# An attention layer's value matmuls in three slots of a group, each key block's columns at once, instead of five pieces in five slots

## The chip, the cores and the metric

The kernel runs on one core of a Trainium2 chip. The metric is the time of one execution on the device in microseconds (us). A core has a matmul engine (TensorE, PE in the profile, with its weight loads as PEld), VectorE (DVE), ScalarE (ACT), GpSimd (POOL) and SyncE (SP), which here only starts DMAs. Each engine works through its own list of instructions in the order in which it is written; semaphores tie the lists together.

## The reference

A transformer layer on x of shape (8, 512, 128): causal attention with 16 heads of 8 channels and rotary positions, a residual, a layer norm, then a linear layer whose input and weight are rounded to a 6-bit format in blocks of 32, a residual and a second layer norm.

```python
q = _apply_rope(proj(wq, bq), cos, sin); k = _apply_rope(proj(wk, bk), cos, sin); v = proj(wv, bv)
att = jnp.einsum('bhtd,bhsd->bhts', q, k) * (1.0 / np.sqrt(D))
att = jax.nn.softmax(jnp.where(causal[None, None], att, NEG_BIG), axis=-1)
y = jnp.einsum('bhts,bhsd->bhtd', att, v)
x = _layernorm(x + project(y))
x = _layernorm(x + mx_linear(x))      # blocks of 32, scale = max |.| / 7.5, rounded to a grid
```

## The kernel before

A block b is one of the 8 sequences of the batch: 512 tokens, 4 tiles of 128. Its 16 heads go in 4 groups g of 4 heads. A group is worked in 10 slots k; in each slot every engine does one bank (128 x 512 numbers) of the softmax:

- `score_unit` (PE, L625 to L631) makes scores of the group two groups ahead, with the causal mask added by two more matmuls, into one of three banks `max_ps`; `row_maxima` (DVE, L1140) reduces them to row maxima. PE may write a bank again once DVE is through with it.
- `softmax_bank` (PE, L649) makes the transposed scores of this group minus the row maxima, into one of two banks `exp_ps`; `exponentials` (ACT, L951) takes their exponential into `prob`. PE may write a bank again once the exponential before last is done.
- `mask` (POOL, L1510), once per two slots, sets the part of `prob` above the diagonal to zero.

The slots of a group hold the four key blocks j so: slots 0 to 3 one head's key block 0 each (512 query columns), slots 4 to 7 key blocks 3 and 1, slots 8 and 9 key block 2.

`value_part` (PE, L670) multiplies the values with the probabilities of the group *before*: for key block j, for query columns from tile `lo` to tile `hi`, it issues one float32 matmul for each of the 4 heads, 32 rows of output each, side by side in `val_ps`. All pieces of a group add up in that bank. The table `VALUES_AT` says in which slot of a group which pieces (j, lo, hi) are issued, always behind that slot's `score_unit` and `softmax_bank`. A piece waits for POOL's masks of its key block; the last one tells ACT that `prob` and, after groups 2 and 3, `val_ps` may be taken:

```python
pe.wait_ge(masked, 5 * (NG * b + g) + (2, 4, 5, 4)[j])
...
if j == 2:
    last.then_inc(val_full, 1)
```

Between the slots, other tables place the rest of the layer: `MISC` on PE (projections of q, k for two blocks on, L585; v rows, output projection and linear rows, L592; transposes, L578; the turn of the row maxima, L702), `ACT_AT`, `DVE_AT` and `POOL_AT` on the others. Those that matter here: the q projection in slot (0, 0) and k's in (1, 4), whose results ACT swaps in halves (L923, `k_swap` at (1, 4) and (1, 6)) and DVE rotates (L1119, `k_cos` at (1, 7)); the turn of row maxima at (0, 3), (1, 5), (2, 2) and (3, 1); and the rounding of the block before: ACT's `half_ulp` (L962, `mag`) at (2, 7), then on POOL `step_down` (L562), three masks, and the rounding steps L566, L570 and L556, then PE's transpose of the rounded rows at (3, 6) (L578) and, after ACT's copy, the linear rows at (3, 8) (L592). In the text, slot (g, k) means slot k of group g.

Of the kernel before, what the change touches and what calls it, by code (L numbers as in the profile page):

```python
# [50 lines left out]
def build_layer(nc, x, xT_in, proj_wT, ffn_w, bias_cols, bias_rows, tables, picks, out):  # L51
# [17 lines left out]
    with ExitStack() as ctx:  # L69
# [197 lines left out]
        def stacked_before(which, f):  # L267

            if which == 1 or is_at(f, 0, 1):
# [18 lines left out]
                  "over_scales": (2, 3), "k_rest": (2, 4), "k_lo": (3, 1), "step_down": (2, 4), "round_add": (2, 9), "round_sub": (2, 9),  # L288
                  "dequantize": (2, 9), "bias2": (3, 2)}

        VALUES_AT = ({0: [(0, 0, 2)], 2: [(0, 2, 4)], 3: [(1, 1, 3)], 4: [(1, 3, 4), (3, 3, 4)], 6: [(2, 2, 4)]},
# [3 lines left out]
        FRONT = ["q", "k"]  # L295
        LAST = ["xd_last", "linear_last"]
        BACK = ["y_back", "project", "xd"]
# [276 lines left out]
        def _(pe):  # L574
# [59 lines left out]
            def softmax_bank(b, g, k, par):  # L634

                n = NG * SLOTS * b + SLOTS * g + k
                if k == 0:
                    pe.wait_ge(maxrow_in, 32 * (NG * b + g + 1))
                if not (is_at(b, 0) and g == 0 and k < 2):
                    pe.wait_ge(exp_done, n - 1)  # L640
                if k < 4:
                    parts = [(k, 0, 0)]
                elif k < 8:
                    parts = [(k - 4, 3, 0), (k - 4, 1, P)]
                else:
                    parts = [(k - 8, 2, 0), (k - 6, 2, 2 * P)]
                for c, j, at in parts:
                    p, s = head(g, c)
                    last = nc.tensor.matmul(exp_ps[k % 2][:, at:at + T - j * P],  # L649
                                            ks[par][half(s), p, j * P:(j + 1) * P],  # L650
                                            qs[par][half(s), p, j * P:T], start=True, stop=True)
                last.then_inc(exp_full, 1)
# [150 lines left out]
            def body(b, par):  # L803
# [3 lines left out]
                for g in range(NG):  # L807
                    for k in range(SLOTS):
# [7 lines left out]
                        if not ahead:  # L816
                            softmax_bank(b, g, k, par)
                        if k in VALUES_AT[g] and not (first and g == 0):
                            for j, lo, hi in VALUES_AT[g][k]:
                                if g == 0:  # L820
# [884 lines left out]
```

## Time and profile before

| | |
|---|---|
| median of 3 runs | 377.45 us (375.8 to 380.52) |
| the profiled execution | 376.36 us, span 374.6 us |
| busy share of the span | PE 89%, DVE 87%, ACT 72%, POOL 64% |
| value matmuls (L670) in the trace | 1488 |

Times within the trace are counted from the start of the span. The trace shows a float32 matmul as two instructions (two passes). A row of the timeline stands for one instruction or a run of equal ones (xN); what stands in brackets at its end is how long the engine had been idle before it and what ended that. In the chain, each line is released by the one above it.

### The profile page before, as it was taken

To read this page: it belongs to the slowest core of one execution; us is meant where nothing else is said; L and a number is where in the kernel's file an instruction comes from. 1 tells how busy PE (TensorE), PEld (TensorE's weight loads), DVE (VectorE), ACT (ScalarE), POOL (GpSimd) and SP (SyncE) were. 2 spreads that over 40 slices of the span, in tenths; PEclk is the share of its full clock that TensorE was granted. 3 is DMA by queue.
4 is the path that set the end of the run, shared out by engine and by line. 5 is a ranking of instruction groups with operands and counts; after the bars stand their busy time and mean duration, and the time that the engine had idled before them with its cause. 6 is when DMAs were issued, how large, how long until landed. Compare 5 with 4: busy or idle time off the path is not lost.

```text
span 374.6 us, 9735 instructions
## 1 busy us (share of the span) xinstructions
PE 334.4 (89%) x3650; PEld 174.9 (47%) x3650; DVE 324.6 (87%) x827; ACT 270.9 (72%) x528; POOL 240.1 (64%) x321
## 2 busy tenths in 40 slices
PE   5789869889999999998999899989999999988753
PEld 1236324445555455554455545554555455533422
DVE  4885686988999999999999999899999999994775
ACT  3581666678887899778977888698878777868321
POOL 4383374545789668956996789686985475465321
PEclk9895588999999999999999999999999999999985
DMA  7350593066123814182417540653146200020100
GB/s 254 137 152 7 198 170 113 4 167 122 35 83 113 157 21 143 51 192 47 144 31 172 88 142 15 180 97 109 38 133 128 59 4 3 4 58 2 31 0 28
DMA packets 27331, 33.99 MB, mean 91 GB/s; under 512 B 3120, under 2 KB 24336, under 8 KB 25936
## 3 DMA queue, kind: packets, MB, share of 16 engines
q1 hardware_dynamic: 26276, 32.25, 34.3%
q10 hardware_dynamic: 1008, 1.12, 0.9%
q8 instruction: 29, 0.48, 0.6%
q14 instruction: 18, 0.15, 0.1%
HBM read 18.15 MB, written 14.68 MB: 88 GB/s over the span
## 4 chain that ended last, share of the span: by engine, by line
DVE 33%; PE 29%; POOL 15%; ACT 11%; issue 8%; DMA 4%; POOLq 0%; ACTq 0%
DVE rowmax L1140 19%; PE val_ps L670 6%; ACT prob L951 6%; PE max_ps L625 5%; POOL prob L1510 5%; PE exp_ps L649 3%; PE misc L585 3%; PE misc L592 3%; DVE stats L1190 2%; POOL rnd L570 2%; POOL rot_b L528 2%; POOL rnd L566 2%; POOL rnd L556 2%; DMA prob<-picks 2%; PE max_ps L629 1%
## 5 line engine op out<-in xcount | busy, mean ns | idle before, releaser
L1140 DVE TENSOR_REDUCE rowmax<-max_ps 128x1 f32<-128x384 f32 (+2 forms) x448 | 212.3, 526 | 23.4 <-PE max_ps L631 22.5
L951 ACT ACTIVATE prob<-exp_ps 128x512 f32<-128x512 f32 x320 | 182.4, 594 | 44.4 <-PE exp_ps L649 42.1
L625 PE MATMUL max_ps<-ks,qs 64*128 64x384 bf16 (+3 forms) x512 | 118.3, 309 | 13.3 <-DVE rowmax L1140 10.7
L649 PE MATMUL exp_ps<-qs,ks 64*128 64x128 bf16 (+3 forms) x512 | 123.6, 306 | 3.6 <-ACT prob L951 3.5
L1510 POOL TENSOR_SCALAR_AFFINE_SELECT prob<-prob 128x512 f32<-128x512 f32 (+1 forms) x160 | 88.4, 565 | 55.4 <-ACT prob L951 55.2
L670 PE MATMUL val_ps<-prob,val 128*32 128x256 f32 (+1 forms) x1488 | 99.7, 355 | 0.0
L629 PE MATMUL max_ps<-causal_bf,sides_bf 64*128 64x256 bf16 (+1 forms) x320 | 79.4, 255 | 0.0
L625 PEld LDWEIGHTS max_ps<-ks,qs 64*128 64x128 bf16 x512 | 35.0, 95 | 88.6 <-issue 51.3
L631 PE MATMUL max_ps<-causal_bf,sides_bf 64*128 64x128 bf16 (+1 forms) x320 | 66.0, 210 | 0.0
L670 PEld LDWEIGHTS val_ps<-prob,val 128*32 128x32 f32 x1488 | 31.3, 108 | 22.8 <-issue 16.5
L649 PEld LDWEIGHTS exp_ps<-qs,ks 64*128 64x128 bf16 x512 | 34.2, 94 | 12.8 <-ACT prob L951 5.3
L631 PEld LDWEIGHTS max_ps<-causal_bf,sides_bf 64*128 64x128 bf16 x320 | 30.6, 97 | 12.2 <-issue 1.1
L629 PEld LDWEIGHTS max_ps<-causal_bf,sides_bf 64*128 64x128 bf16 x320 | 30.6, 97 | 7.1 <-issue 1.3
L923 ACT ACTIVATE rot_b<-misc,bcol 64x512 f32<-64x512 f32 x32 | 21.8, 682 | 12.1 <-PE misc L585 11.7
L968 ACT ACTIVATE x<-x,nmr,rstd 128x128 f32<-128x128 f32 x48 | 23.8, 496 | 6.1 <-DVE nmr L1203 6.0
L585 PE MATMUL misc<-xT,wT 128*128 128x512 f32 x32 | 19.6, 702 | 3.6 <-DMA bcol<-bias_cols 1.7
L543 POOL TENSOR_TENSOR part<-rot_b,part 128x512 bf16<-128x512 f32 x14 | 16.2, 1158 | 9.5 <-ACT part L936 9.5
L528 POOL TENSOR_TENSOR rot_b<-rot_b,tab 128x512 f32<-128x512 f32 x14 | 17.8, 1273 | 4.3 <-ACT rot_b L923 4.3
L533 POOL TENSOR_TENSOR rot_a<-rot_a,rot_b 128x512 f32<-128x512 f32 x14 | 17.8, 1269 | 1.2 <-POOL rot_b L528 0.3
L1523 POOL TENSOR_TENSOR vpe<-mv,eps 128x4 f32<-128x4 f32 x14 | 2.8, 202 | 24.5 <-DVE mv L1197 24.5
L538 POOL TENSOR_TENSOR rot_b<-rot_a,part 128x512 f32<-128x512 f32 x14 | 16.2, 1157 | 1.0 <-ACT part L932 1.0
L1525 POOL TENSOR_TENSOR rstd<-vpe,half 128x4 f32<-128x4 f32 x14 | 14.3, 1021 | 1.1
(164 smaller groups left out, 407.8 us busy)
## 6 DMA issues: line engine op xcount, KB each, us to landing
qs<-q_parts SPq DMA_DIRECT2D x14, 384.0 KB
ks<-k_parts SPq DMA_DIRECT2D x14, 384.0 KB, 6.3
q_parts<-part SPq DMA_DIRECT2D x8, 384.0 KB, 2.6
k_parts<-part SPq DMA_DIRECT2D x8, 384.0 KB, 2.6
q_parts<-part SPq DMA_DIRECT2D x8, 256.0 KB, 3.0
k_parts<-part SPq DMA_DIRECT2D x8, 256.0 KB, 2.9
x_res<-x SPq DMA_DIRECT2D x8, 256.0 KB, 3.3
xT<-xT SPq DMA_DIRECT2D x7, 256.0 KB, 2.8
```

Of the source, the lines that this page charges most:

```text
L528: eng.tensor_tensor(rot_b[:, which, :], rot_b[:, which, :], sin, ALU.mult).then_inc(sine_done, 1)
L585: nc.tensor.matmul(use.ps[:, :], wT[:, w, :], xT[par][:, :], start=True, stop=True)\
L625: nc.tensor.matmul(bank[:, at:at + width], qs[par][half(s), p, i * P:width], ks[par][half(s), p, 0:width], start=at == 0, stop=False, skip ...
L629: nc.tensor.matmul(diagonal, sides_bf[rows, 0, :], causal_bf[rows, 0, 0:w, :], start=False, stop=False, skip_group_check=True)
L631: nc.tensor.matmul(diagonal[:, :, 64:P], sides_bf[rows, 1, :], causal_bf[rows, 1, 0:w, 64:P], start=False, stop=True, skip_group_check=Tru ...
L649: last = nc.tensor.matmul(exp_ps[k % 2][:, at:at + T - j * P], ks[par][half(s), p, j * P:(j + 1) * P], qs[par][half(s), p, j * P:T], start ...
L670: last = nc.tensor.matmul(val_ps[32 * c:32 * c + VW, at:at + width], value_columns(par, j, g, c), pr, start=starts, stop=j == 2 and g in ( ...
L923: last = nc.scalar.activation(rot_b[to:to + 64, which, :], use.ps[at:at + 64, :], ACT.Identity, bias=bcol[at:at + 64, which:which + 1])
L951: nc.scalar.activation(prob[g % 2][:, k, :], exp_ps[k % 2][:, :], ACT.Exp, scale=EXP_SCALE).then_inc(exp_done, 1)
L968: one = nc.scalar.activation(h[:, i, :], h[:, i, :], ACT.Identity, bias=nmr[:, which, i:i + 1], scale=rstd[:, which, i:i + 1])
L1140: return V.tensor_reduce(to, scores, X, ALU.max)
L1510: G.affine_select(out=at, in_=at, compare_op=ALU.is_ge, fill=0.0, base=0, pattern=pattern, channel_multiplier=-1).then_inc(masked, 1)
```

## The change

Of the five pieces per group, those of key block 0 (columns of tiles 0 and 1, then 2 and 3) become one of 512 columns, those of key block 1 (tiles 1 and 2, then 3) one of 384, and key block 3 (128 columns) moves to the slot of key block 2 (256 columns). The four rows of the table are for the groups 0 to 3 in which the pieces are issued.

```diff
-        VALUES_AT = ({0: [(0, 0, 2)], 2: [(0, 2, 4)], 3: [(1, 1, 3)], 4: [(1, 3, 4), (3, 3, 4)], 6: [(2, 2, 4)]},
-                     {5: [(0, 0, 2)], 6: [(0, 2, 4)], 7: [(1, 1, 3)], 8: [(1, 3, 4), (3, 3, 4)], 9: [(2, 2, 4)]},
-                     {1: [(0, 0, 2)], 2: [(0, 2, 4)], 3: [(1, 1, 3)], 5: [(1, 3, 4), (3, 3, 4)], 7: [(2, 2, 4)]},
-                     {0: [(0, 0, 2)], 1: [(0, 2, 4)], 2: [(1, 1, 3)], 4: [(1, 3, 4), (3, 3, 4)], 5: [(2, 2, 4)]})
+        VALUES_AT = ({0: [(0, 0, 4)], 3: [(1, 1, 4)], 6: [(3, 3, 4), (2, 2, 4)]},
+                     {5: [(0, 0, 4)], 7: [(1, 1, 4)], 9: [(3, 3, 4), (2, 2, 4)]},
+                     {1: [(0, 0, 4)], 3: [(1, 1, 4)], 6: [(3, 3, 4), (2, 2, 4)]},
+                     {0: [(0, 0, 4)], 2: [(1, 1, 4)], 4: [(3, 3, 4), (2, 2, 4)]})
```

The order on PE changes, that on the other engines does not. On PE at the start of block 3, slot (0, 0) with its value piece (L670) and the q projection (L585), then the first score matmul of slot 1; before:

```order
L625 MATMUL max_ps0<-ks1,qs1 128x512
L629 MATMUL max_ps0<-causal_bf,sides_bf 128x128
L631 MATMUL max_ps0<-causal_bf,sides_bf 128x64
L649 MATMUL exp_ps0<-qs1,ks1 128x512
L670 MATMUL val_ps<-prob1,val0 32x256 x4
L585 MATMUL misc0<-xT1,wT 128x512
L625 MATMUL max_ps1<-ks1,qs1 128x512
```

On PE at the same place with the change:

```order
L625 MATMUL max_ps0<-ks1,qs1 128x512
L629 MATMUL max_ps0<-causal_bf,sides_bf 128x128
L631 MATMUL max_ps0<-causal_bf,sides_bf 128x64
L649 MATMUL exp_ps0<-qs1,ks1 128x512
L670 MATMUL val_ps<-prob1,val0 32x512 x4
L585 MATMUL misc0<-xT1,wT 128x512
L625 MATMUL max_ps1<-ks1,qs1 128x512
```

The four matmuls of the piece have 512 columns instead of 256, in front of the projection and the scores.

On PE in group 2 of block 3, from slot 1's value piece to slot 4's first score matmul, with the turn of the row maxima (L702); before:

```order
L670 MATMUL val_ps<-prob1,val1 32x256 x4
L625 MATMUL max_ps2<-ks0,qs0 128x512
L629 MATMUL max_ps2<-causal_bf,sides_bf 128x128
L631 MATMUL max_ps2<-causal_bf,sides_bf 128x64
L649 MATMUL exp_ps0<-qs1,ks1 128x512
L670 MATMUL val_ps<-prob1,val1 32x256 x4
L702 MATMUL misc1<-ident_bf,rowmax 32x128
L625 MATMUL max_ps0<-ks0,qs0 128x512
L629 MATMUL max_ps0<-causal_bf,sides_bf 128x128
L631 MATMUL max_ps0<-causal_bf,sides_bf 128x64
L649 MATMUL exp_ps1<-qs1,ks1 128x512
L670 MATMUL val_ps<-prob1,val1 32x256 x4
```

On PE at the same place with the change:

```order
L670 MATMUL val_ps<-prob1,val1 32x512 x4
L625 MATMUL max_ps2<-ks0,qs0 128x512
L629 MATMUL max_ps2<-causal_bf,sides_bf 128x128
L631 MATMUL max_ps2<-causal_bf,sides_bf 128x64
L649 MATMUL exp_ps0<-qs1,ks1 128x512
L702 MATMUL misc1<-ident_bf,rowmax 32x128
L625 MATMUL max_ps0<-ks0,qs0 128x512
L629 MATMUL max_ps0<-causal_bf,sides_bf 128x128
L631 MATMUL max_ps0<-causal_bf,sides_bf 128x64
L649 MATMUL exp_ps1<-qs1,ks1 128x512
L670 MATMUL val_ps<-prob1,val1 32x384 x4
```

Three pieces of 256 columns in slots 1, 2 and 3 have become one of 512 and one of 384 in slots 1 and 3; the turn of the maxima stands without a piece ahead of it.

On PE later in the same group, from slot 6's exponent matmuls (L649) over slot 7; before:

```order
L649 MATMUL exp_ps0<-qs1,ks1 128x128
L649 MATMUL exp_ps0<-qs1,ks1 128x384
L625 MATMUL max_ps1<-ks0,qs0 128x384
L625 MATMUL max_ps1<-ks0,qs0 128x128
L629 MATMUL max_ps1<-causal_bf,sides_bf 128x256
L631 MATMUL max_ps1<-causal_bf,sides_bf 128x2x64
L649 MATMUL exp_ps1<-qs1,ks1 128x128
L649 MATMUL exp_ps1<-qs1,ks1 128x384
L670 MATMUL val_ps<-prob1,val1 32x256 x4
```

On PE at the same place with the change:

```order
L649 MATMUL exp_ps0<-qs1,ks1 128x128
L649 MATMUL exp_ps0<-qs1,ks1 128x384
L670 MATMUL val_ps<-prob1,val1 32x128 x4
L670 MATMUL val_ps<-prob1,val1 32x256 x4
L625 MATMUL max_ps1<-ks0,qs0 128x384
L625 MATMUL max_ps1<-ks0,qs0 128x128
L629 MATMUL max_ps1<-causal_bf,sides_bf 128x256
L631 MATMUL max_ps1<-causal_bf,sides_bf 128x2x64
L649 MATMUL exp_ps1<-qs1,ks1 128x128
L649 MATMUL exp_ps1<-qs1,ks1 128x384
```

The group's last piece, now with key block 3, has moved from behind slot 7's matmuls to ahead of them.

## Rows read from the trace of the kernel before

**Rows 1.** The page, parts 1 (busy time) and 4 (chain).

```profile
PE 334.4 (89%) x3650; PEld 174.9 (47%) x3650; DVE 324.6 (87%) x827; ACT 270.9 (72%) x528; POOL 240.1 (64%) x321
...
DVE 33%; PE 29%; POOL 15%; ACT 11%; issue 8%; DMA 4%; POOLq 0%; ACTq 0%
```

**Rows 2.** Windows, one block: us, then PE, PEld, DVE, ACT, POOL busy, clock, DMA.

```profile
140.67:179.94 39.27, 37.43 (x450) 20.28 (x452) 37.13 (x98) 32.72 (x65) 30.85 (x40) 1.00 0.41 104
```

**Rows 3.** Timeline of DVE, its four waits in one block.

```profile
144.71 0.69 DVE L1140 TENSOR_REDUCE rowmax<-max_ps 128x1 f32<-128x512 f32 x1 [0.32 <-PE max_ps L631]
...
157.45 0.75 DVE L1140 TENSOR_REDUCE rowmax<-max_ps 128x1 f32<-128x384 f32 x2 [0.48 <-PE max_ps L631]
...
162.62 0.69 DVE L1140 TENSOR_REDUCE rowmax<-max_ps 128x1 f32<-128x512 f32 x1 [0.37 <-PE max_ps L631]
...
178.34 0.76 DVE L1140 TENSOR_REDUCE rowmax<-max_ps 128x1 f32<-128x384 f32 x2 [0.30 <-PE max_ps L631]
```

**Rows 4.** Timeline of PE, one value piece and the next score.

```profile
150.56 0.64 PE L670 MATMUL val_ps<-prob,val 128*32 128x256 f32 x8
151.13 0.39 PE L625 MATMUL max_ps<-ks,qs 64*128 64x512 bf16 x1
```

**Rows 5.** Timeline of PE, two longer runs of float32 matmuls.

```profile
200.32 1.13 PE L585 MATMUL misc<-xT,wT 128*128 128x512 f32 x2
...
347.48 1.07 PE L692 MATMUL max_ps<-prob,val 128*32 128x256 f32 x16
```

**Rows 6.** Chain that ended last, in order: start, us, what.

```profile
57.33 1.01 PE val_ps L670 x8
59.28 0.65 PE val_ps L670 x8
...
148.49 0.52 ACT mag L962
...
150.30 2.19 POOL prob L1510 x3
...
156.27 0.66 PE misc L578 x4
...
158.72 1.13 PE misc L592 x8
...
160.49 0.64 PE val_ps L670 x8
...
162.62 0.69 DVE rowmax L1140
```

**Rows 7.** Timeline of PE, group 2, slots 1 to 7.

```profile
142.62 0.64 PE L670 MATMUL val_ps<-prob,val 128*32 128x256 f32 x8
...
145.17 0.33 PE L625 MATMUL max_ps<-ks,qs 64*128 64x384 bf16 x1
...
147.53 0.32 PE L649 MATMUL exp_ps<-qs,ks 64*128 64x384 bf16 x1
```

**Rows 8.** Timeline of ACT and POOL, group 2.

```profile
145.81 0.60 ACT L951 ACTIVATE prob<-exp_ps 128x512 f32<-128x512 f32 x1 [0.36 <-PE exp_ps L649]
...
149.08 1.28 POOL L562 TENSOR_TENSOR xq<-xq,mag 128x512 f32<-128x512 f32 x1 [0.33 <-ACT mag L962]
```

**Rows 9.** Timeline of ACT and DVE, group 1, from slot 6.

```profile
177.32 0.60 ACT L951 ACTIVATE prob<-exp_ps 128x512 f32<-128x512 f32 x1 [0.18 <-PE exp_ps L649]
177.95 0.68 ACT L923 ACTIVATE rot_b<-misc,bcol 64x512 f32<-64x512 f32 x1
179.01 0.74 DVE L1119 SCALAR_TENSOR_TENSOR rot_a<-misc,bcol,tab 128x512 f32<-128x512 f32 x1
```

**Rows 10.** Timeline of DVE, first slots of block 1 and of block 6.

```profile
84.48 1.89 DVE L1140 TENSOR_REDUCE rowmax<-max_ps 128x1 f32<-128x512 f32 x3 [1.03 <-PE max_ps L631]
86.94 0.76 DVE L1140 TENSOR_REDUCE rowmax<-max_ps 128x1 f32<-128x384 f32 x2 [0.57 <-PE max_ps L631]
...
279.35 1.28 DVE L1140 TENSOR_REDUCE rowmax<-max_ps 128x1 f32<-128x512 f32 x2
```

## The prediction

> **What bounds the kernel now.** I read the page first: over the whole span PE is busy for 89% and VectorE (DVE) for 87% [rows 1], so neither share says which of them sets the time, and the chain that ended last is spread over DVE, PE, GpSimd (POOL) and ScalarE (ACT) [rows 1]. Then the windows: in the middle the kernel repeats itself every 39.27 us, once per block, and three such windows in a row read the same to 0.02 us; in one, DVE works 37.13 us, so at most 2.1 us of a block can be gained from anything that keeps DVE waiting, and the granted clock is 1.00, the upper of the two levels [rows 2]. Third, DVE's timeline in one block shows where it waits: four times, each time for scores from PE, 0.32 us in group 2, 0.48 in group 3, 0.37 at the start of the next block and 0.30 in its group 1 [rows 3]. Fourth, the chain of waits through the longest stretch between them: ACT's Abs for the rounding of the block before (mag), POOL's masks and rounding steps, PE's turn of the rounded rows (L578), PE's linear rows (L592), the value piece of slot 0, and after the q projection DVE's reduction at 162.62 [rows 6]. From there DVE works without a wait for some ten microseconds, so what delays that chain delays the block.
>
> I write a slot as (group, slot).
>
> **What the change does to PE alone.** A piece of 4 heads x 256 columns starts at 150.56 and the next score starts at 151.13: it holds PE for 0.57 us [rows 4]. Sixteen matmuls of the same form in a row, that is two pieces without anything between, take 1.07 us against 0.64 for one, so 256 more columns cost 0.43 us [rows 5]. A piece of 512 should hold PE for 0.57 + 0.43 = 1.00 us, one of 384 (or 128 and 256 together) for 0.57 + 0.21 = 0.78. The two passes of a full-width f32 matmul of 512 columns take 1.13 us with their tail [rows 5], 0.49 more than the 0.64 of a 256 piece with its tail, so 0.43 to 0.49 bounds the step from 256 to 512; I take 0.43, from the same form. Per group PE then has 1.00 + 2 x 0.78 = 2.56 us of pieces in place of 5 x 0.57 = 2.85, and two slots more in which scores of neighbouring slots overlap. So PE gets shorter by at least 0.3 us a group. But the same columns now stand in front of other instructions, and PE works its list in order: the score and exponent matmuls of the next slots wait behind a longer piece. What this does to DVE, ACT and POOL is worked out place by place in one block.
>
> *(0,0): +0.43.* The piece lies between the linear rows and the q projection, on the chain: 158.72, 160.49, then the projection, then DVE at 162.62 after a wait [rows 3, 6]. It grows from 256 to 512 columns, and slot 1's scores come 0.43 us later. DVE is already waiting there (0.37), so nothing covers it. Slot 2 loses its piece, but that is behind the wait.
>
> *Group 1, slots 5 to 9: +0.1.* DVE's 0.30 wait here is for slot 7's scores [rows 3], which come some 0.3 earlier since slot 6 has no piece. But slot 6's scores and exponents come 0.43 later, behind the long piece of slot 5. ACT starts slot 6's exponential at 177.32 after waiting for PE, and right behind it the half of k that it swaps (0.68 us) [rows 9]; both move by 0.43. DVE's k rotation at 179.01 needs that swap: it ends at 177.95 + 0.68 + 0.43 = 179.06 instead of 178.63, so the rotation moves from 179.01 to about 179.1, although DVE could have been there earlier. The wait changes its place.
>
> *Group 2, slots 1 to 4: +0.2.* From the first piece (142.62) to slot 4's score (145.17) PE takes 2.55 us, with pieces of 256 in slots 1, 2 and 3 [rows 7]. After, slot 1 has 512 and slot 3 has 384, since key block 1 takes column 3 along: 1.78 us of pieces against 1.71. Two scores between them make up the rest, 0.42 each (2.55 - 1.71 = 0.84). Slot 2 has no piece now, but the matmul that turns the row maxima (L702), which lay in the tail of a piece, then needs a switch of its own; I price it like that of a piece, 0.57 - 0.43 = 0.14. So 1.78 + 0.84 + 0.14 = 2.76, and +0.2; without the switch it would be +0.1. ACT already waits 0.36 us for slot 4 [rows 8], so it gets the whole of it.
>
> *Group 2, slots 6 and 7: +0.3.* Before, 256 columns stood in slot 7 behind its exponent matmuls (147.53) [rows 7]; now 384 stand in slot 6, ahead of them. Slot 6's exponents wait for ACT to end slot 4, at 145.81 + 0.60 + 0.3 (the two delays so far) = 146.7; then the piece, and slot 7's exponent matmul starts about 147.9 instead of 147.53. ACT needs it at about 148.2 and gets it at 148.5: 0.3 more. Behind that exponential stands mag, and POOL had waited 0.33 for mag [rows 8]; from there the chain of rows 6 is without a gap to DVE. So these three delays, 0.6 together, reach PE's turn of the rounded rows and DVE at 162.62.
>
> *Group 3: nothing.* Its pieces (slots 0, 2, 4) make ACT up to 1 us late at slot 5 (0.6 from group 2 and 0.43 from slot 0), but PE waits at slot 6 for POOL's rounded rows anyway, and that wait is 0.6 longer now; slot 5's piece is gone. If the cover is not enough it costs up to 0.4 a block.
>
> Nothing moves on another engine, nor any DMA. A group has 16 matmuls for 24, each two passes in the trace, with as many weight loads fewer; these lay beside matmuls, inside the 0.57, and are counted with it.
>
> **The sum.** One block: 0.43 + 0.1 + 0.2 + 0.3 = 1.03 us. This holds for the four passages from block 1 to block 5: 4.1. The passages from 5 to 6 and 6 to 7 have no q projection, and DVE comes to slot 1 without a wait (279.35) [rows 10], which leaves the 0.6 of group 2: 1.2. Into block 1, DVE waits 1.03 behind slot 0's piece and 0.57 behind slot 3's [rows 10]: 0.43 + 0.21 = 0.6. In block 0 PE runs its first piece at half clock (1.01 us, the next 0.65) [rows 6]; one of 512 there costs 1.01 + 0.85 against 1.66 for both: +0.2. In block 7 DVE's last reductions and the quantization stand before the end: 0. Sum: 4.1 + 1.2 + 0.6 + 0.2 = 6.1. The profiled execution took 376.36, so 382.5; the median of the runs shown is 377.45, 1.1 above, which would give 383.6. I say 383.
>
> Bounds of the two terms that no row shows: group 2 may give back its 0.32 wait (-0.3) or lose what every longer piece adds (0.9); group 1 gives -0.3 to +0.4. A block then has between -0.2 and 1.7 us.
>
> **The rivals.**
> *PE's shorter work pays.* If slots 7 of group 1 and 3 of group 2 come earlier and ACT's swap and exponentials keep up, two of DVE's four waits go, 0.62 us in each of six blocks, and what slot (0,0) costs is won back in front of it: 376.4 - 3.7 = 372.7. For it speaks that PE is the engine waited for in all four; against it, that ACT waits for PE right behind each of the longer pieces (0.18, 0.36) [rows 8, 9]. All 1.5 us of waits gone would give 367. Chance 0.12, of which 0.03 for faster by over 2%.
> The Trainium skill ("Perfetto Trace Analysis", section "Matmuls") says that larger matmuls are more efficient than smaller ones where they are possible; by that rule alone this rival is the outcome. The trace agrees for PE by itself (1.00 against 2 x 0.57) and not, as I read it, for the engines that wait on it.
>
> *Hidden.* Group 2's chain has a slack that I don't see, and only (0,0) counts: 376.4 + 5 x 0.43 = 378.5. POOL has 15% of the chain [rows 1], partly as releaser of pieces in group 2, which may be a true wait where I count PE's own time. Chance 0.18.
>
> *Worse.* Group 3's late ACT reaches the turn (0.4 in six blocks) and DVE's wait for slot 6 in group 1 (0.33) is not made up in five: 382.5 + 2.4 + 1.7 = 386.6. It decides where ACT ends slot 6 of group 3 after POOL's rounded rows are there. Chance 0.22.
>
> **How the numbers follow.** The forecast has 0.48 (380 to 385.5 on its own). The range takes in "hidden" and "worse" with the spread of the runs: 376.5 to 387.5, with 0.1 left out below and some 0.08 above. Two per cent is about what a measurement of this kernel can tell from no change: 369.9 and 385 against 377.45. Faster 0.03; slower by over 2% is the rival "worse" and about a fifth of the forecast: 0.32; within 0.65.
>
> **What would show it.** In the profile after: pieces of 512 that hold PE for 1.00 us; a block of about 40.3 us; DVE's wait at slot (0,1) near 0.8; its wait in group 1 moved from slot 7 to slot 6, with the k rotation no earlier; ACT's wait for group 2's slot 4 near 0.55 and a new one at slot 7 of about 0.3; PE's wait for POOL at (3,6) longer. A block of 39.3 or less would prove the chain wrong, as would mag that is no later against the start of its block.

## The result and the profile after

The changed kernel takes 386.29 us (median of 4, 384.39 to 387.6) against 376.62 (median of 4, 375.42 to 380.52): ratio 1.032 [1.022, 1.043]. A second measurement gave 387.58 against 376.32, ratio 1.031 [1.027, 1.035]. It is slower by 3%, where I had 383 and "within 2%" as the likeliest; 386.29 lies in the range of 376.5 to 387.5. The profiled execution took 385.44 us, its span is 383.7, that is 9.1 more than before. Executions of one kernel differ by several us with the part of them that TensorE runs at half granted clock, and the ratios leave out those that this disturbs most.

The page of the kernel after, parts 1, 2 (only the granted clock, a digit per 9.6 us) and 4:

```profile
PE 333.7 (87%) x3152; PEld 166.7 (43%) x3154; DVE 326.9 (85%) x827; ACT 269.1 (70%) x528; POOL 239.4 (62%) x321
...
PEclk9795679999999999999999999999999999986995
...
PE 39%; DVE 29%; ACT 12%; POOL 12%; issue 5%; DMA 2%; POOLq 0%; ACTq 0%; DVEq 0%
```

PE has 498 instructions fewer than in [rows 1] and is busy for 0.7 us less, yet its share of the chain has grown from 29% to 39%. The digits 8 and 6, five and four places from the end, are new: a stretch at half clock inside block 7.

DVE's start at slot (0,1) marks the blocks. Windows of the kernel after between two such starts, and then block 7 from its slot (0,1) to the end in three parts (columns as in [rows 2]):

```profile
124.76:165.18 40.42, 36.79 (x388) 19.25 (x385) 37.72 (x96) 32.56 (x66) 30.84 (x39) 1.00 0.40 101
165.18:205.61 40.43, 36.81 (x388) 19.27 (x385) 37.71 (x97) 32.57 (x66) 30.85 (x39) 1.00 0.40 102
322.28:342.30 20.02, 17.62 (x192) 8.71 (x191) 19.67 (x61) 15.74 (x32) 10.56 (x18) 1.00 0.11 29
342.30:352.50 10.20, 8.32 (x48) 1.68 (x44) 4.33 (x7) 5.52 (x10) 4.33 (x6) 0.50 0.00 1
352.50:383.70 31.20, 18.34 (x142) 10.14 (x142) 18.81 (x67) 10.20 (x22) 8.53 (x16) 0.83 0.06 18
```

The same three parts of block 7 in the kernel before:

```profile
316.03:336.05 20.02, 18.56 (x231) 9.46 (x223) 19.68 (x61) 15.64 (x32) 10.58 (x18) 1.00 0.11 29
336.05:346.25 10.20, 8.77 (x102) 3.77 (x99) 4.95 (x7) 8.43 (x15) 5.97 (x8) 1.00 0.01 2
346.25:374.60 28.35, 15.53 (x114) 8.35 (x112) 18.81 (x67) 7.44 (x17) 7.60 (x15) 0.80 0.07 19
```

So the 9.1 us have two parts. A block takes 40.42 in place of 39.27 (+1.15), and at block 7's slot (0,1) the kernel is 322.28 - 316.03 = 6.25 us late. From there to the end it takes 61.42 in place of 58.57, 2.85 more: in ten microseconds at clock 0.50 (the 1.2 GHz level) PE gets through 48 instructions where the kernel before, whose pieces are more and shorter, got through 102 at full clock.

Where the 1.15 us of a block are, in the timelines of one block of the kernel after: DVE's waits, as in [rows 3], with the k rotation behind one of them,

```profile
145.74 1.29 DVE L1140 TENSOR_REDUCE rowmax<-max_ps 128x1 f32<-128x512 f32 x2 [0.36 <-PE max_ps L631]
159.58 0.76 DVE L1140 TENSOR_REDUCE rowmax<-max_ps 128x1 f32<-128x384 f32 x2 [0.48 <-PE max_ps L631]
165.18 0.69 DVE L1140 TENSOR_REDUCE rowmax<-max_ps 128x1 f32<-128x512 f32 x1 [0.79 <-PE max_ps L631]
170.66 1.18 DVE L1203 SCALAR_TENSOR_TENSOR nmr<-mv,rstd 128x4 f32<-128x4 f32 x1
180.48 1.41 DVE L1140 TENSOR_REDUCE rowmax<-max_ps 128x1 f32<-128x384 f32 x4 [0.33 <-PE max_ps L631]
181.86 0.75 DVE L1119 SCALAR_TENSOR_TENSOR rot_a<-misc,bcol,tab 128x512 f32<-128x512 f32 x1
182.53 0.26 DVE L1203 SCALAR_TENSOR_TENSOR nmr<-mv,rstd 128x4 f32<-128x4 f32 x1
193.81 0.74 DVE L1230 TENSOR_SCALAR mag<-mag 128x512 f32<-128x512 f32 x1
```

ACT's and POOL's, group 2 (as in [rows 8]), ACT's half swap and POOL's product with the sine in group 0,

```profile
147.63 0.60 ACT L951 ACTIVATE prob<-exp_ps 128x512 f32<-128x512 f32 x1 [0.56 <-PE exp_ps L649]
150.03 0.60 ACT L951 ACTIVATE prob<-exp_ps 128x512 f32<-128x512 f32 x1 [0.31 <-PE exp_ps L649]
151.22 1.27 POOL L562 TENSOR_TENSOR xq<-xq,mag 128x512 f32<-128x512 f32 x1 [0.85 <-ACT mag L962]
168.52 0.68 ACT L923 ACTIVATE rot_b<-misc,bcol 64x512 f32<-64x512 f32 x1
170.56 1.27 POOL L528 TENSOR_TENSOR rot_b<-rot_b,tab 128x512 f32<-128x512 f32 x1
```

and the same swap, product and two DVE steps in the kernel before:

```profile
165.75 0.68 ACT L923 ACTIVATE rot_b<-misc,bcol 64x512 f32<-64x512 f32 x1
167.78 1.27 POOL L528 TENSOR_TENSOR rot_b<-rot_b,tab 128x512 f32<-128x512 f32 x1
168.13 0.94 DVE L1203 SCALAR_TENSOR_TENSOR nmr<-mv,rstd 128x4 f32<-128x4 f32 x1
190.53 0.74 DVE L1230 TENSOR_SCALAR mag<-mag 128x512 f32<-128x512 f32 x1
```

DVE's wait at slot (0,1) has grown by 0.42 (0.37 to 0.79); ACT's wait for group 2's slot 4 by 0.20 (0.36 to 0.56), and there is a new one of 0.31 for slot 7, so that POOL's wait for mag grows by 0.52 (0.33 to 0.85); and DVE's small step L1203 takes 0.24 longer (0.94 to 1.18). That is 0.42 + 0.20 + 0.31 + 0.24 = 1.17; DVE's waits in groups 2, 3 and 1 stay within 0.04 of what they were. These are waits of two engines, but DVE's own list gives the same sum: counted from slot (0,1), it runs 0.21 late behind L1203, 0.72 late at L1230, a rounding step that follows POOL's L562 (27.91 before, 28.63 now), and 1.15 late at the next slot (0,1). The 0.24 of L1203 was not in my sum. L1203 ends with POOL's product L528 both times: 168.13 + 0.94 = 169.07 and 167.78 + 1.27 = 169.05; 170.66 + 1.18 = 171.84 and 170.56 + 1.27 = 171.83. Counted from slot (0,1), the product starts at 5.16 before and 5.38 after, since the swap ahead of it moved from 3.13 to 3.34: PE's piece in slot 3 of group 0 has 384 columns in place of 256, and the exponentials on ACT's list come later by that much. Two more rows of the kernel after, POOL's mask ahead of the L1203 at 182.53 and an L1203 with POOL idle, show how long the step takes by itself:

```profile
182.35 0.41 POOL L1510 TENSOR_SCALAR_AFFINE_SELECT prob<-prob 128x256 f32<-128x256 f32 x1
290.38 0.15 DVE L1203 SCALAR_TENSOR_TENSOR nmr<-mv,rstd 128x4 f32<-128x4 f32 x1
```

Alone it takes 0.15; at 182.53 it starts behind the mask and ends with it to 0.03 us.

### The profile page after: what moved, and what is told of

Its sections match the earlier page's. It is cut to its first block, busy times and chain, and to the rows that moved or that the text cites. A ratio compares the mean times of both kernels' runs of the same rounds, so it can differ in the third digit from the quotient of the medians.

```text
span 383.7 us, 8741 instructions
## 1 busy us (share of the span) xinstructions
PE 333.7 (87%) x3152; PEld 166.7 (43%) x3154; DVE 326.9 (85%) x827; ACT 269.1 (70%) x528; POOL 239.4 (62%) x321
## 4 chain that ended last, share of the span: by engine, by line
PE 39%; DVE 29%; ACT 12%; POOL 12%; issue 5%; DMA 2%; POOLq 0%; ACTq 0%; DVEq 0%
DVE rowmax L1140 17%; PE val_ps L670 10%; ACT prob L951 7%; PE exp_ps L649 6%; PE max_ps L625 6%; PE misc L585 5%; POOL prob L1510 4%; PE misc L592 3%; POOL rnd L570 2%; POOL rnd L566 2%; ACT rot_b L923 2%; DVE stats L1190 2%; POOL rnd L556 2%; DVE nmr L1203 1%; DMA bcol<-bias_cols 1%
## 5 line engine op out<-in xcount | busy, mean ns | idle before, releaser
L649 PE MATMUL exp_ps<-qs,ks 64*128 64x384 bf16 (+3 forms) x512 | 123.3, 310 | 11.5 <-ACT prob L951 10.3
L625 PE MATMUL max_ps<-ks,qs 64*128 64x384 bf16 (+3 forms) x512 | 113.7, 308 | 12.6 <-DVE rowmax L1140 8.3
L670 PE MATMUL val_ps<-prob,val 128*32 128x512 f32 (+1 forms) x992 | 89.1, 455 | 0.0
L629 PE MATMUL max_ps<-causal_bf,sides_bf 64*128 64x256 bf16 (+1 forms) x320 | 78.4, 254 | 0.0
L625 PEld LDWEIGHTS max_ps<-ks,qs 64*128 64x128 bf16 x512 | 36.1, 95 | 89.4 <-DVE rowmax L1140 50.1
L649 PEld LDWEIGHTS exp_ps<-qs,ks 64*128 64x128 bf16 x512 | 34.2, 95 | 29.0 <-ACT prob L951 22.0
L670 PEld LDWEIGHTS val_ps<-prob,val 128*32 128x32 f32 x992 | 21.7, 110 | 15.5 <-issue 11.2
L585 PE MATMUL misc<-xT,wT 128*128 128x512 f32 x32 | 21.1, 752 | 3.5 <-DMA bcol<-bias_cols 2.1
L528 POOL TENSOR_TENSOR rot_b<-rot_b,tab 128x512 f32<-128x512 f32 x14 | 17.8, 1275 | 4.7 <-ACT rot_b L923 4.7
```

Of the source, the lines that this page charges most:

```text
L528: eng.tensor_tensor(rot_b[:, which, :], rot_b[:, which, :], sin, ALU.mult).then_inc(sine_done, 1)
L585: nc.tensor.matmul(use.ps[:, :], wT[:, w, :], xT[par][:, :], start=True, stop=True)\
L625: nc.tensor.matmul(bank[:, at:at + width], qs[par][half(s), p, i * P:width], ks[par][half(s), p, 0:width], start=at == 0, stop=False, skip ...
L629: nc.tensor.matmul(diagonal, sides_bf[rows, 0, :], causal_bf[rows, 0, 0:w, :], start=False, stop=False, skip_group_check=True)
L670: last = nc.tensor.matmul(val_ps[32 * c:32 * c + VW, at:at + width], value_columns(par, j, g, c), pr, start=starts, stop=j == 2 and g in ( ...
```

## The experiments: one block

**Slot (0,0) alone.** The kernel before with columns 0 to 3 of key block 0 at once in group 0's slot 0, and nothing else:

```diff
-        VALUES_AT = ({0: [(0, 0, 2)], 2: [(0, 2, 4)], 3: [(1, 1, 3)], 4: [(1, 3, 4), (3, 3, 4)], 6: [(2, 2, 4)]},
+        VALUES_AT = ({0: [(0, 0, 4)], 3: [(1, 1, 3)], 4: [(1, 3, 4), (3, 3, 4)], 6: [(2, 2, 4)]},
```

> The kernel before, with one edit: in slot (0, 0) key block 0's 512 columns at once, and no piece in (0, 2). The first theory, that a longer piece costs what it delays of the work behind it: the q projection and the scores of slot (0, 1) come 0.43 us later, DVE's wait there goes from 0.37 to 0.80, and a block takes 39.27 + 0.43 = 39.70 us; over the blocks with a q projection that is 5 x 0.43 = 2.1 us, a ratio of about 1.006. The rival, that fewer and longer pieces make PE's work shorter and this pays: 39.27 or less. The rival that the loss is one of the granted clock alone: 39.27 in the middle of the kernel, where the clock is 1.00.

Measured: a block of 39.71, +0.44, DVE's wait at 0.79 and L1203 at 0.94. Median 383.4 of four executions (one of them 377.3) against 378.0 in that session; the profiled execution had a stretch at half clock in block 7 (342.8 to 353.0). The price of this one piece is as predicted.

**Group 2's last piece back in slot 7.** The kernel after, with `7: [(3, 3, 4), (2, 2, 4)]` in place of `6:` in group 2's row:

> The changed kernel, with one edit: in group 2 the last piece (key blocks 3 and 2) stands in slot 7 again, behind that slot's exponent matmuls, and not in slot 6. First theory: slot 7's exponential and ACT's mag behind it come 0.3 us earlier in the block, and a block takes 40.42 - 0.3 = 40.1 us. Rival, that it is the number and the length of the pieces and not their place that counts: 40.42 as in the changed kernel.

Measured: 40.19 in blocks without half clock. 0.24 of the 0.30 of slots 6 and 7 come back; slot 7's piece is still 384 columns long, but that the other 0.06 are due to this is not shown. The step is right in place and nearly in size. One execution: 387.37.

**Group 0's other pieces back.** The kernel after with group 0's row from the first experiment, so that slot 3 has 256 columns again and the rest its own slots:

> The changed kernel, with one edit: in group 0 key block 0 stays one piece of 512 in slot 0, but the pieces behind it are those of the kernel before (256 columns in slot 3, 256 in slot 4, 256 in slot 6). A theory formed from the two traces: the piece of 384 in slot 3 makes slot 4's exponential 0.21 us later, with it ACT's swap, slot 5's exponential, POOL's mask and POOL's product with the sine (L528), and DVE's small step nmr (L1203) does not end before that product does. Then a block takes 40.42 - 0.21 to 0.24 = 40.2 us and nmr in group 0 takes about 0.94 us as before instead of 1.18. If nmr only happens to end there: 40.42.

Measured: 40.20, 0.23 less than after, and L1203 back at 0.94 (start 169.59, with POOL's product at 169.24). This is the missed term. The run shortens the pieces of slots 3, 4 and 6 together; that slot 3's is the cause is read from the swap, which had come 0.21 later and stands right behind slot 4's exponential. One execution: 385.38. Of the 1.15 us, 1.15 - 0.44 - 0.24 - 0.23 = 0.24 is left for the longer pieces in group 2's slots 1 to 4, where ACT's wait grew by 0.20; no run changes these alone.

**Groups 1 and 3 alone.** The kernel before with only the rows of groups 1 and 3 from the change:

> The kernel before, with the new rows of the table for groups 1 and 3 alone; groups 0 and 2 as before. First theory: in these groups nobody who sets the end waits for what stands behind a longer piece, so a block takes 39.27 us within 0.1 (DVE's wait of 0.30 in group 1 moves from slot 7 to slot 6). Rival, that PE's shorter work pays where it is not in the way: 38.9 or less (0.3 us of DVE's wait back). Rival, that every longer piece costs: 39.6 or more.

Measured: 39.26, no change; DVE's wait in group 1 is 0.32 and stands before slot 6's reduction, as foretold. Median 378.8 against 378.0, and in the profiled execution again a stretch at half clock (335.4 to 345.6) in block 7. So the longer pieces of these two groups cost a block nothing. Two of the ten executions took 369.54 and 372.13, less than any other execution of any kernel here. Neither was profiled; their mean clocks of 0.978 and 0.966 leave 16 and 25 us at half clock, by an estimate from span and mean, where the profiled execution of the kernel before has 39. The ratio of 0.983 [0.975, 0.990] rests on these two alone, so whether this version is faster is open.

## The experiments: block 7

Every profiled execution so far except that of the kernel before had half clock in block 7, and in all of them it began 20 to 24 us after slot (0,1). My first theory was that the longer pieces there bring it on.

**Block 7 alone back, and block 7 alone changed.** The first is the kernel after with the old table in the last block, the second the kernel before with the new one there:

```diff
+                values_at = VALUES_LAST if is_at(b, B - 1) else VALUES_AT
...
-                        if k in VALUES_AT[g] and not (first and g == 0):
-                            for j, lo, hi in VALUES_AT[g][k]:
+                        if k in values_at[g] and not (first and g == 0):
+                            for j, lo, hi in values_at[g][k]:
```

> The kernel after, with only the last block (7) back on the five-slot table of before. Theory (block 7's own loss, 61.44 us from its slot (0,1) to the end against 58.58 before, comes from the long pieces inside block 7: the granted clock fell to half in 342.3 to 352.6): the blocks stay at 40.42 us, and block 7 takes about 58.6 again, so the profiled time is 2.85 us less than that of after, near 382.6. Rival 1 (the clock falls in block 7 because of what the seven blocks before it did): block 7 still takes 61 and shows a stretch at half clock; no gain, 385.4. Rival 2 (the half clock comes and goes from one execution to the next, whatever the table): block 7 takes 58.6 or 61 by whether such a stretch is in it, and kernels with either table show both.

> The kernel before, with only the last block (7) on the three-slot table. Theory: blocks of 39.27 us as before, and block 7 longer than its 58.58 by about 2.9, with a stretch of some 10 us at half clock in its groups 2 and 3 (from about 336 us); profiled time near 379.2. Rival 1 (the seven blocks before it make the clock fall): block 7 stays at 58.6, and 376.4. Rival 2 (half clock comes and goes by execution): either, with no tie to the table. If a block 7 without such a stretch still takes longer than 58.58, the long pieces cost there by their length, as in the other blocks (up to 0.42 + 0.2 + 0.5 us).

Measured: blocks as expected (40.43 and 39.27). With the old table in block 7 the profiled execution still had half clock there, for 17.1 us, and block 7 took 64.4; its four times are 379.0 to 391.8 (median 382.55 against 377.33 for the kernel before; ratio 1.011 [1.003, 1.019]). With the new table it had 10.2 us at half clock and 61.3 (median 380.07, ratio 1.006 [1.002, 1.010]). So the new table isn't needed for the clock to fall: my theory was wrong as I had put it. The run with slot (0,0) alone shows the same, since its groups 2 and 3 of block 7 are those of the kernel before.

**Both kernels once more.** No edit; second profiled executions.

> The kernel before, unchanged, for a second profiled execution. So far a stretch at half clock lay in block 7 (20 to 24 us after its slot (0,1)) of the one profiled execution of after and of seven experiments, whichever table block 7 had, and in none of the one of before. Theory (such a stretch comes by execution, at places where TensorE waits, and before's profiled execution happened to have none in block 7): blocks of 39.27 us again, and if a half-clock stretch of about 10 us lies in block 7, its 58.58 us grow to 61 to 62 and the time is 379 to 382; without one 58.6 and 376. Rival (only kernels with changed pieces show it): 58.6 us every time.

> The kernel after, unchanged, for a second profiled execution and more times. Blocks of 40.42 us again. Theory (the half clock in block 7 comes by execution): executions at the granted clock of before's profiled one (0.948) take 376.4 + 6.3 = 382.7 us, and those with a lower one more, on a line beside before's own line of time against clock. Rival (block 7 is 2.9 us longer by the table itself): at 0.948 the time is 385.5.

The kernel before this time took 385.59 us, more than the 379 to 382 expected: the half clock in block 7 lasted 17.1 us and not 10, and two other blocks had 3.4 us of it each. Its block 7 in windows, with the stretch at half clock as the middle row, and then PE's waits there from the timeline (L702 turns the row maxima at slot (2,2)):

```profile
319.48:340.70 21.22, 19.36 (x247) 9.83 (x239) 20.18 (x62) 16.46 (x34) 11.18 (x18) 1.00 0.10 27
340.70:357.80 17.10, 15.98 (x100) 6.21 (x104) 5.95 (x15) 8.75 (x16) 4.99 (x8) 0.50 0.00 1
357.80:383.90 26.10, 13.92 (x102) 7.29 (x94) 16.80 (x61) 6.36 (x15) 7.31 (x14) 0.83 0.07 21
```

```profile
338.09 0.24 PE L702 MATMUL misc<-ident_bf,rowmax 128*32 128x128 bf16 x1 [0.95 <-DVE rowmax L1164]
341.05 1.09 PE L649 MATMUL exp_ps<-qs,ks 64*128 64x128 bf16 x4 [0.74 <-ACT prob L951]
```

In the first profiled execution of the kernel before, the same two waits, with the clock at full until 363.2:

```profile
334.63 0.24 PE L702 MATMUL misc<-ident_bf,rowmax 128*32 128x128 bf16 x1 [0.95 <-DVE rowmax L1164]
337.59 0.88 PE L649 MATMUL exp_ps<-qs,ks 64*128 64x128 bf16 x4 [0.74 <-ACT prob L951]
```

And in the kernel after, where the clock fell at 342.3, with the matmuls between the two waits:

```profile
340.89 0.24 PE L702 MATMUL misc<-ident_bf,rowmax 128*32 128x128 bf16 x1 [1.45 <-DVE rowmax L1164]
342.17 0.48 PE L649 MATMUL exp_ps<-qs,ks 64*128 64x128 bf16 x4
343.84 0.60 PE L649 MATMUL exp_ps<-qs,ks 64*128 64x128 bf16 x2 [1.19 <-ACT prob L951]
```

Block 7 is the only one whose groups 2 and 3 have no scores of a next block to compute, so PE waits there. In the kernel before the fall (340.7) comes in the second wait. In the kernel after it comes between the two, behind the wait of 1.45 and 0.35 us before PE begins the second one, so the 1.19 is no cause of it. It comes in one of the two profiled executions of the kernel before, where the first wait is 0.95, and in both of the kernel after, where it is 1.45 and 1.47. The second execution of after has blocks of 40.44, half clock from 344.4 to 354.6 and 61.5 for block 7; one of its other blocks has 3.4 us at half clock and takes 42.85, which is why it took 387.59 against 385.44. The expectation by the granted clock decided nothing, as none of its four executions came near 0.948.

**The waits filled.** Eleven matmuls that compute nothing, in block 7 only, at the places where PE waits; in the kernel before, in the kernel after, and in the kernel before with the new table in block 7:

```diff
+            BUSY = {(2, 2): 3, (2, 5): 3, (2, 8): 1, (2, 9): 2, (3, 3): 1, (3, 5): 1}
+
+            def hold_clock(b, at):
+                if is_at(b, B - 1) and at in BUSY:
+                    if at == (2, 2):
+                        pe.wait_ge(max_done, SLOTS * NG * B)
+                    for _ in range(BUSY[at]):
+                        nc.tensor.matmul(max_ps[2][:, :], ident_bf[:, :], qs[0][:, 0, :], start=True, stop=True)
```

> The kernel before, with eleven matmuls of 512 bf16 columns that compute nothing added in block 7's groups 2 and 3, at the places where TensorE waits there (three at slot (2,2) ahead of the turn of the maxima, three at (2,5), three at (2,8) and (2,9), two in group 3). Theory (the clock falls in block 7 because TensorE has waits of 0.6 to 1.5 us there, with no scores left to compute): no half-clock stretch there, so that the time is that of the best executions of before, 375 to 376, more often, and block 7 takes 58.6 to 59. Rival 1 (it falls by what came earlier in the program): the stretch is there in spite of them. Rival 2 (the added matmuls cost): each holds TensorE 0.21 us; if none of it lay in a wait, 2.3 us more.

> The kernel after, with the same eleven added matmuls of 512 bf16 columns in block 7's groups 2 and 3 that took the half clock out of block 7 in the kernel before. Theory (in block 7 the three-slot table costs only what its waits do to the clock: two waits of TensorE of 1.47 and 1.12 us there against 0.95 and 0.74, and the clock at half right after them in both profiled executions): no half clock in block 7, which takes 59.3 to 59.6 us in place of 61.44; blocks stay at 40.42; and the whole stands 6.3 us above the kernel before with these matmuls (378.1), near 384, and 2.5 to 3.5 less than after's 387. Rival (the table itself makes block 7 2.9 us longer): 62 us with the clock at full, and no time gained.

> The kernel before with the three-slot table in block 7 alone, and the same eleven added matmuls there. Theory: block 7 without half clock takes what it took with before's table and these matmuls, 59.26 us, give or take 0.3, and the median is that kernel's, 378; without the added matmuls it was 380.1 at a mean granted clock of 0.940. Rival (the table itself costs in block 7): 62 us, and 381.

Measured, none with half clock in block 7's groups 2 and 3: the kernel before with them takes 59.3 in block 7, the kernel after 58.9, the kernel before with the new table there 58.9. The windows of the kernel after with the eleven matmuls:

```profile
164.86:205.29 40.43, 36.81 (x387) 19.26 (x385) 37.74 (x96) 32.60 (x66) 30.90 (x39) 1.00 0.41 102
322.03:342.05 20.02, 18.09 (x191) 8.81 (x190) 19.67 (x61) 15.67 (x32) 10.50 (x17) 1.00 0.11 29
342.05:352.25 10.20, 9.58 (x88) 3.59 (x85) 4.67 (x7) 7.86 (x16) 5.29 (x7) 1.00 0.00 1
352.25:380.90 28.65, 15.77 (x116) 8.59 (x114) 18.81 (x67) 7.98 (x19) 8.13 (x15) 0.81 0.07 19
```

The middle row now reads 1.00 where it read 0.50. The waits got shorter, they didn't go: the first is 0.99 us where it was 1.45, with the added matmuls (L810) behind it, and the second 0.26 where it was 1.19:

```profile
340.18 0.82 PE L810 MATMUL max_ps<-qs,ident_bf 128*128 128x512 bf16 x3 [0.99 <-DVE rowmax L1150]
343.62 0.39 PE L649 MATMUL exp_ps<-qs,ks 64*128 64x128 bf16 x2 [0.26 <-ACT prob L961]
```

Whether it is the shorter waits or the added work that keeps the clock up, these runs don't separate. The median of the kernel after with them is 382.33 (381.99 to 382.69) against 377.10 for the kernel before in that session, ratio 1.015 [1.008, 1.021]: 4 to 5 us of the slowdown are gone with eleven matmuls, and the 5.2 that stay are near the 6.25 that the blocks up to block 7 had cost. The kernel before with the new table in block 7 takes 376.81, ratio 0.998 [0.994, 1.002], where it took 380.07 without them. With the clock at full and the same added matmuls, block 7 takes 58.9 with the new table and 59.3 with before's. So the table itself costs block 7 nothing, and the 2.85 us are the half clock. In the kernel before, the eleven matmuls don't pay, other than expected: 378.09 against 376.32, ratio 1.007 [1.003, 1.011]; block 7 is 0.7 longer, as not all of them lie in a wait, and by the mean clocks below its clock is often at full without them.

## The experiments: a version that beats both

The term of slot (0,0) has a far end: with no piece there at all, DVE's 0.37 of [rows 3] should go.

```diff
-        VALUES_AT = ({0: [(0, 0, 2)], 2: [(0, 2, 4)], 3: [(1, 1, 3)], 4: [(1, 3, 4), (3, 3, 4)], 6: [(2, 2, 4)]},
+        VALUES_AT = ({2: [(0, 0, 2)], 3: [(0, 2, 4)], 4: [(1, 1, 3)], 5: [(1, 3, 4), (3, 3, 4)], 6: [(2, 2, 4)]},
```

> The kernel before, with group 0's first two pieces (of 256 columns) moved from slots 0 and 2 to slots 2 and 3, and the 384 and the 128 + 256 behind them to slots 4 and 5; the other groups as before. Theory (the pieces in slot (0,0) stand ahead of the scores and the sum that DVE's first step of the block waits for, 0.37 us of wait at slot (0,1) before and 0.79 with 512 columns there): without any piece in that slot the wait goes, and a block takes 39.27 - 0.37 = 38.9 us, or some 2.2 us less in all, near 374.2. Rival 1 (that wait's end is another engine's, not PE's): 39.27, no change. Rival 2 (the wait turns up later in the group, since a 384 in slot 4 and 384 in slot 5 push ScalarE's exp and swap, GpSimd's product behind them and with it DVE's small step at slot (0,6), as the 512 in slot 3 did for 0.21): between 38.9 and 39.27.

Measured: blocks of 38.94 (expected 38.9), and no wait at slot (0,1). The median is 377.97 against 377.33 all the same, since 6 of its 10 executions had a mean clock of 0.944 or less (3 of the 19 of the kernel before in that session); the ratio is 0.993 [0.987, 0.998].

With group 2's pieces moved to slots 0, 2, 4, 7 and 8 as well (in every block, the last one too, other than the expectation says):

> As the run with group 0's pieces later, and in addition group 2's pieces moved out of the way of the steps that ScalarE waits for there: slots 0, 2, 4, 7, 8 in place of 1, 2, 3, 5, 7 (the last block keeps before's table). Theory (what the three-slot version lost in group 2, 0.21 in slots 1 to 4 and 0.30 in slots 6 and 7, is the far end of a wait that the kernel before has there too, 0.36 us of ScalarE at slot 4): with that wait gone as well a block takes 38.9 - 0.3 = 38.6 us, some 4 us less than before in all, near 372.5. Rival (ScalarE's wait moves to slot 7 or 8, where the late pieces now stand, or group 3 starts later by the same amount): 38.9, as with group 0's alone.

Measured: 39.26. The theory fails and the rival is still too kind: mag comes 0.17 earlier against slot (0,1), but PE's turn of the rounded rows 0.33 later, and what group 0 won is gone. Median 379.48.

Group 0's pieces late with the eleven matmuls, and then with six of them (`{(2, 2): 3, (2, 5): 3}`):

> Group 0's pieces later (slots 2 to 6, as in the earlier run that had a block of 38.94) and the same eleven added matmuls in block 7. Theory: blocks of 38.94 us and no half clock in block 7, so 373 to 374 at the median, against 377.5 for the kernel before. Rival: the half clock comes all the same, and the median is that of the run without the added matmuls, near 378.

> Group 0's pieces later (block of 38.94 us) and only six of the added matmuls, those next to the two longest waits of TensorE in block 7 (three at slot (2,2), three at (2,5)). Theory: the eleven cost 0.7 us where nothing waits, these six no more than half of it, so that block 7 takes about 59.0 and the median is 375.0 or less. Rival (the waits behind them are enough for the clock to fall): half clock in block 7, and a median of 377 to 378, as without any added matmul.

Measured: 375.38 against 376.32, ratio 0.997 [0.994, 0.999], with eleven (I had expected 373 to 374); 374.07 (372.81 to 375.48, 12 executions) against 377.10, ratio 0.992 [0.989, 0.995], with six, and block 7 at 58.8. Both kept block 7 at full clock where they were profiled. By its median the last one is the fastest kernel of this study: 0.8% better than before and some 3% better than the change.

## Why the prediction was right and wrong

- **A piece of 512 holds PE for 1.00: right.** It starts at 144.24 in the trace of after, the next score at 145.24.
- **Slot (0,0), +0.43: right** in place and size (0.37 to 0.79; 39.71 with it alone).
- **Group 1, +0.1: the wait moved as said** from slot 7 to slot 6 (0.30, now 0.33), and the k rotation came no earlier. Its price is not there: 39.26 with groups 1 and 3 changed alone.
- **Group 2, +0.2 and +0.3: right**, 0.20 and 0.31 in ACT's rows, and 0.51 on DVE's list between L1203 and L1230.
- **Group 3, nothing: right.** PE's wait for POOL's rounded rows (L578) is 0.68 where it was 0.20, the cover I named.
- **Slot 3's piece in group 0: mis-sized.** I gave its 0.21 to block 1 only (where the wait of [rows 10] grew as said, from 0.57 to 0.79), as if it were hidden in the others. There DVE indeed doesn't wait for PE; the delay reaches it by way of ACT's swap and POOL's product, as 0.24 more in L1203. The four passages cost 4.64 where I had 4.1 and block 1's 0.21. The Trainium skill ("SBUF — State Buffer", section "SBUF: two separate sides") says that a DVE instruction with two SBUF inputs and a GpSimd instruction that reads SBUF hold one port pair in turn, each for its whole length; the trace agrees: L1203 reads two, takes 0.15 with POOL idle, and where a mask or the product of POOL had started first it ends with that instruction to 0.03 us.
- **The passages 5 to 6 and 6 to 7, 1.2: 1.37. The opening, 0.6 without slot 3's piece: 0.25**, read from DVE's start at block 1's slot (0,1), 84.73 against 84.48; its wait there did grow by the 0.43 (1.03 to 1.46), but no loss shows in block 0. This term is not settled: in the second profiled executions the same starts are 83.50 and 83.66, so executions of one kernel differ there by more than the term. The sum up to block 7, 6.1 against 6.25 measured, is partly luck: the blocks cost 0.5 more than I had and the opening some 0.4 less.
- **Block 7, nothing: the step that failed,** and the one that put the time past 2%. I priced the pieces of block 7 by their length and DVE's cover, and that holds (58.9 with the waits filled, against 58.57). What I didn't look at was PE's own clock where its work runs thin: 2.85 us, in a stretch of 10.2 us at half granted clock that begins behind a wait of 1.45. The kernel before had no such stretch in the execution that I started from and one of 17.1 us in its second, so the size of this term depends on the executions that are compared.
- **The rival "worse"** named 386.6, close to the time, but for other reasons: neither group 3's late ACT nor group 1's wait cost anything in the run with those two groups alone, and in the kernel after the terms found leave nothing of the 1.15 for them. That the time lies in the range is luck. **"PE's shorter work pays"** and its rule on larger matmuls: PE did become shorter, by 0.6 us a block (37.43 to 36.81) where I had at least 0.3 a group, and no block gained by it.

What stays open is how much likelier the three-slot table makes the fall. All eight executions of after had a mean clock of 0.946 or less, 21 of the 75 of the kernel before that were timed beside the experiments; with the new table in block 7 alone 7 of 10, and 1 of 10 with the waits filled. But 6 of 10 had it too with before's own pieces in groups 2 and 3 of block 7 (group 0's late), so the table isn't all of it. The mean counts the opening too, so it tells of block 7 only roughly: the profiled execution with six matmuls has 0.945 and no half clock there. Of the twelve profiled executions without added matmuls eleven have a stretch at half clock in block 7, of the five with them none; but the former are mostly among the lowest of their kernel's executions in mean clock, so eleven of twelve is no measure of the rest.

## What to carry to other kernels

Fewer, larger matmuls shorten PE's own list, but a piece is paid by whoever waits for the instruction behind it: place pieces by what stands behind them, and look there first for a slot that should have none. A step that looks covered on the engine that waits must be followed through the lists of the others, for a short DVE instruction can inherit the delay of GpSimd's long one. And a stage in which TensorE's work thins out must be priced at both levels of its clock, with more than one execution profiled.

## What the runs showed of the hardware

- In the second execution of the kernel before, the granted clock went to half after a wait of 0.95 us and within one of 0.74, with TensorE at work on either side (block 7: 64.4 for 58.6). The same waits at full clock in its first execution show that it isn't decided by the kernel alone. The Trainium skill ("TensorE: Matmul & The Clock Gate", section "A second HAM failure mode: psum-queue depth-cycling") says of another kernel that frequent short idle times between groups of matmuls make the clock swing between its levels. The trace agrees that waits this short can go with a fall, here one fall and one rise in block 7 of one execution and none in the other.
- It also happens inside the steady blocks, in one or two blocks of some executions: 3.4 us at half clock cost 2.3 to 2.4 there (41.57 for 39.27 in the second execution of the kernel before, 42.62 for 40.20 in the run with group 0's other pieces back). In the latter 1.5 of it is DVE waiting longer for PE, and 0.9 is an L1203 that for this delay starts 0.14 behind POOL's product (182.73 and 182.59) and takes 1.14 in place of 0.26.
- With six matmuls that compute nothing, next to two waits, the clock stayed at full through groups 2 and 3 of block 7 in the profiled execution, and the 12 times lie within 2.7 us (8.9 for the kernel before in that session).
